# The head cycles of a vision tower's tokenizer: order of the second half's work, and the place of the reciprocal-root estimate

## The chip, the cores and the metric

The kernel runs on 1 core of one Trainium2 chip. The metric is the time of one execution on the device in microseconds (us). TensorE is called PE (its weight loads PEld), VectorE DVE, ScalarE ACT, GpSimd POOL, SyncE SP.

## The reference

The tower is a Fourier neural operator over 128 images of 64 x 64 pixels with 32 channels, then an attention layer and a feed-forward layer over its tokens. Both later parts are left as they are by the change. What the tokenizer computes:

```python
h = layer_norm(x @ fc0_w + fc0_b, ln0_g, ln0_b)          # 3 -> 32 channels
for i in range(4):
    x1 = spectral_conv(h, w1[i], w2[i])    # rfft2, 12x12 modes mixed, irfft2
    x2 = einsum('bchw,oc->bohw', h, conv_w[i]) + conv_b[i]
    h = layer_norm(x1 + x2, ln_g[i], ln_b[i])
    if i < 3:
        h = gelu(h)
h = gelu(h @ fc1_w + fc1_b)                # 32 -> 128
h = gelu(h @ fc2_w + fc2_b)                # 128 -> 64
h = h @ fc3_w + fc3_b                      # 64 -> 1, a token of each pixel
```

The layer norm is over the 32 channels: mean by centred weights, the variance as a sum of squares, then the reciprocal root. The last three lines are called the head here.

## The kernel before, in words

A unit u is a group of four images at one stage k (0 is the first norm, 1 to 4 are the Fourier layers), its 32 channels x 4 images on the 128 partitions. A block of 40 units takes eight groups, in two batches b of four groups g, through the five stages; four blocks make 160 cycles (`CYCLES`), and `stage(u)` gives k = u % 40 // 8 with b and g. So of each block of 40 cycles the last eight start units of stage 4, and their heads run one cycle later: head cycles are those with u % 40 = 33 to 39 and 0 (u > 0), 32 in all. Each engine has its own loop over u, written out by hand, and the engines meet only by semaphores (`need(engine, semaphore, count)`); an engine works strictly in its written order.

In cycle u, PE does for unit u the convolution (`pointwise`, L437, or L442 at stage 0) and the inverse DFT along y (`inverse_y`, L454) into banks 0 to 3 of PSUM, each in two halves w; between the halves `spread` (L473) brings the reciprocal root of unit u-1 to all channels, from the tile `rstd`. `variance` (L551) sums the squares of unit u into bank 0, first half w=0 from POOL's squares (`xsq`, POOL L829), second half w=1 from ACT's (`hturn`, `square`, L852). `inverse_x` (L542) is the inverse DFT along x of unit u+1 into banks 2 and 3, in two halves, each followed by DVE's transpose `turn_z` (L741) into `zturn`; the second half waits for the first transpose. It is absent where unit u+1 has stage 0 (u % 40 = 39 and 0).

In a head cycle PE also runs `hidden(u-1, n)`, the first layer (L566, 32 to 128, eight steps n into banks 4 to 7), `second` (L578, eight steps into banks 2 and 3, the last into 4 and 5) and `third` (L590, four steps into banks 1 and 6). `hidden` 0 and 1 stand in the middle of the cycle, the rest in `head`, in the order second 0, hidden 2, second 1, hidden 3, second 2, third 0, ...; third 3 falls into the next cycle. ACT's `gelu_one` (L887, two instructions a step, into `xsq`) follows `hidden`, its `gelu_two` (L897, into `hturn`) follows `second`. `second` j waits for gelu_one j and gelu_two j-1; second 0 also for both transposes, as it writes their banks. Since the tiles are shared, gelu_one 1 overwrites POOL's squares and gelu_two 0 overwrites ACT's.

ACT's other work in a cycle: `copy_out` (L841, twice, frees the banks of the convolution), `final` (L858, norm's scale and bias, and the Gelu at stages 1 to 3), `mix_copy` (L864), `spectrum` (L876), and `estimate` (L868), which reads bank 0 and writes a first reciprocal root to `rstd`. It needs another function table than Gelu; a load (ACT_TABLE_LOAD) stands ahead of it, and a one-element Gelu into the tile `warm` (L923) behind it, so that Gelu's table comes back early. DVE's `statistics` (L746 to L758) are five instructions that refine `rstd`; the first of them is the last reader of bank 0, and `pointwise(u+1, 0)` waits for it (`need(pe, st_done, NST * (u - 1) + 1)` in terms of its own u), `spread` for all five. DVE's `scale` (L688) multiplies h by the spread root; `token_start` and `token_end` (L765, L771) take the third layer's sums out of banks 1 and 6. `pointwise(u+1, 0)` waits for `token_start` too. Weight mixing (`mix` on PE, L496; copies of its results by DVE L710 and ACT L864; the next product waits for the copy before it) falls in the cycles u % 40 = 33 and 34 among the head cycles.

Of the kernel before, what the change touches and what calls it, by code (L numbers as in the profile page):

```python
# [31 lines left out]
LAYERS = 4  # L32
# [107 lines left out]
CYCLES = NIMG // (2 * BI) * 40  # L140
# [3 lines left out]
def stage(u):  # L144

    n = u % 40
    return n // 8, n // 4 % 2, n % 4
# [7 lines left out]
def inverses(u):  # L155

    return u // 40 * 32 + max(u % 40 - 8, 0)


def heads(u):  # L160

    return u // 40 * 8 + max(u % 40 - 32, 0)


def mixing(u):


    n = u % 40 - 6
    return u // 40 * 8 + n // 4 if u < FINAL and n >= 0 and n % 4 == 0 and n < 32 else None
# [20 lines left out]
def tokenizer(nc, ctx, a, tokens):  # L190
# [7 lines left out]
    def need(engine, semaphore, count):  # L198

        if count > 0:  # L200
            engine.wait_ge(semaphore, count)
# [212 lines left out]
    def _(pe):  # L414
# [139 lines left out]
        def hidden(u, n):  # L554
            k, b, g = stage(u)
            hi = heads(u)
            if n == 0:
                need(pe, h_done, 2 * u + 1)
                need(pe, z_done, 4 * u + 4)
            else:  # L560
                need(pe, h_done, 2 * u + 2)
                need(pe, m1_done, (hi * NSTEP + n) * 2)
            x4, w, ip = n // 4, n // 2 % 2, n % 2
            for q in range(4):
                rows = slice(32 * q, 32 * q + 32)
                m = mm(ps[:, 4 + q, :], f1[rows, :], h[b][rows, g, 2 * ip + x4, w, :], start=True, stop=True)  # L566
            m.then_inc(m1_mm, 1)
# [35 lines left out]
        for u in range(CYCLES + 1):  # L603
            now, last = u < CYCLES, u >= 1
            turning = last and stage(u - 1)[0] < LAYERS
            following = u + 1 < CYCLES and stage(u + 1)[0] > 0
            m, first = mixing(u), mixing(u + 1)
            if now:
                pointwise(u, 0)
                if stage(u)[0]:  # L610
                    inverse_y(u, 0)
            if u >= 2 and stage(u - 2)[0] == LAYERS:
                third(u - 2, 3)
            if last:
                for j in range(4):
                    spread(u - 1, j)
            if now:
                pointwise(u, 1)
                if stage(u)[0]:
                    inverse_y(u, 1)  # L620
            if turning:
                forward_y(u - 1, 0)
            elif last:
                hidden(u - 1, 0)
            if first is not None:
                mix(u, first, 0, 0)
            elif m is not None:
                mix(u, m, 1, 1)
            if following:
                inverse_x(u + 1, 0)  # L630
            if turning:
                forward_y(u - 1, 1)
            elif last:
                hidden(u - 1, 1)
            if first is not None:
                mix(u, first, 0, 1)
            elif m is not None:
                mix(u, m, 2, 0)
            if now:
                variance(u, 0)  # L640
                variance(u, 1)
            if following:
                inverse_x(u + 1, 1)
            if first is not None:
                mix(u, first, 1, 0)
            elif m is not None:
                mix(u, m, 2, 1)
            if turning:
                forward_x(u - 1)
            elif last:  # L650
                head(u - 1)
# [3 lines left out]
    def _(dve):  # L655
# [79 lines left out]
        def turn_z(u, oh):  # L735


            ii = inverses(u)
            need(dve, ix_mm, 2 * ii + oh + 1)
            need(dve, y_mm, 2 * u)  # L740
            v.transpose(zt[:, :, oh, :, :],  # L741
                        ps[:, 2:4, :].rearrange("p i (n c) -> p i c n", c=16)).then_inc(zt_done, 1)
# [18 lines left out]
        def token_start(u):  # L761
            hi = heads(u)
            need(dve, m3_mm, 4 * hi + 3)
            need(dve, tok_out, 4 * 16 * hi)
            v.tensor_scalar(tok[:], ps[:, 1, :], b3[:, 0:1], None, ALU.add).then_inc(m3_cp, 1)  # L765
# [7 lines left out]
        for u in range(CYCLES + 1):  # L773
            now, last = u < CYCLES, u >= 1
            if u >= 2 and stage(u - 2)[0] == LAYERS:
                token_end(u - 2)
            turning = last and stage(u - 1)[0] < LAYERS
            following = u + 1 < CYCLES and stage(u + 1)[0] > 0
            m, first = mixing(u), mixing(u + 1)
            if last:  # L780
                for j in range(4):
                    scale(u - 1, j)
            if m is not None and fresh(m):
                centred(m, 6)
                centred(m, 7)
            if turning:
                turn_h(u - 1, 0)
                turn_h(u - 1, 1)
            if first is not None:
                if fresh(first):  # L790
                    for i in range(4):
                        centred(first, i)
                mix_copy(first, 0, 0)
            elif m is not None:
                mix_copy(m, 1, 1)
                if fresh(m):
                    centred(m, 8)
                    centred(m, 9)
            if following:
                turn_z(u + 1, 0)  # L800
            if turning:
                turn_x(u - 1)
            if first is not None:
                mix_copy(first, 0, 1)
                if fresh(first):
                    centred(first, 4)
                    centred(first, 5)
            elif m is not None:
                mix_copy(m, 2, 0)
                if fresh(m):  # L810
                    centred(m, 10)
                    centred(m, 11)
            if following:
                turn_z(u + 1, 1)
            if now:
                statistics(u)
            if last and not turning:
                token_start(u - 1)
        token_end(CYCLES - 1)

    @block.gpsimd
# [10 lines left out]
    def _(act):  # L832
# [33 lines left out]
        def estimate(u):  # L866
            need(act, var_mm, 2 * u + 2)
            s.activation(rstd[:], ps[:, 0, :], ACT.Abs_reciprocal_sqrt, bias=epst[:, 0:1]).then_inc(rs_done, 1)  # L868
# [10 lines left out]
        def gelu_one(u, n):  # L879
            hi = heads(u)  # L880
            need(act, m1_mm, hi * NSTEP + n + 1)
            if n == 0:
                need(act, fx_mm, forwards(u))
            for x5 in range(2):
                if n >= 2:
                    need(act, m2_mm, (hi * NSTEP + n - 2) * 2 + x5 + 1)
                s.activation(g1[:, n % 2, x5, :], ps[:, 4 + 2 * x5:6 + 2 * x5, :].rearrange("p a n -> p (a n)"),  # L887
                             ACT.Gelu, bias=b1[:, 0:1]).then_inc(m1_done, 1)

        def gelu_two(u, j):  # L890
            hi = heads(u)
            need(act, m2_mm, (hi * NSTEP + j) * 2 + 2)
            if j == 0:
                need(act, fy_mm, 2 * forwards(u))
            need(act, m3_mm, 4 * hi + j // 2)
            bank = 2 if j < NSTEP - 1 else 4
            s.activation(g2[:, j % 2, :, :], ps[:, bank:bank + 2, :], ACT.Gelu, bias=b2[:, 0:1]).then_inc(m2_done, 1)  # L897

        def head(u):
            for n in range(1, NSTEP + 1):  # L900
                if n < NSTEP:
                    gelu_one(u, n)
                gelu_two(u, n - 1)

        for u in range(CYCLES + 1):
            now, last = u < CYCLES, u >= 1
            turning = last and stage(u - 1)[0] < LAYERS
            m, first = mixing(u), mixing(u + 1)
            if now:
                copy_out(u, 0)  # L910
            if last:
                final(u - 1, 0)
                final(u - 1, 1)
            if now:
                copy_out(u, 1)
            if last and not turning:
                gelu_one(u - 1, 0)
            if now:
                square(u, 1)
            if now:  # L920
                estimate(u)
                if 0 < stage(u)[0] < LAYERS or last and not turning:
                    s.activation(warm[:], epst[:], ACT.Gelu)  # L923
            if first is not None:
                mix_copy(first, 1, 0)
            elif m is not None:
                mix_copy(m, 2, 1)
            if turning:
                spectrum(u - 1)
            elif last:  # L930
                head(u - 1)
# [716 lines left out]
```

## Time and profile before

| | us |
|---|---|
| median of the 3 runs | 5022.4 |
| lowest and highest of them | 5020.88, 13644.08 |
| profiled execution | 5026.5 |
| its span, first to last instruction | 5024.7 |
| PE busy | 4225.0 (84%) |
| ACT busy | 3174.7 (63%) |
| DVE busy | 2918.1 (58%) |
| POOL busy | 686.7 (14%) |
| mean granted clock of PE, share of full | 0.844 |

The highest run stands alone at more than twice the others; the median is near the profiled execution. The profile is of one execution, and instructions are timed in it from the span's start. Neither engine's busy share says what the time depends on: matmuls are pipelined and their ends modelled, so starts are compared with starts. A timeline row shows in brackets how long the engine stood idle before it and what ended that. Where one row stands for several instructions of a kind, "x8" counts them, and the engine's next row starts when they are issued.

### The profile page before, as it was taken

Reading aid. Unit: us, or ns where it says so; the run is one execution under the profiler, and the core shown is the slowest. Engines: PE = TensorE matmul, PEld = TensorE weight load, DVE = VectorE, ACT = ScalarE, POOL = GpSimd, SP = SyncE. Lnnn points to the kernel's source line nnn. Section 1 sums busy time; section 2 is a strip of 40 time slices with the busy share of each in tenths; the row PEclk is TensorE's granted clock in tenths of the full one; section 3 lists DMA queues with packets and bytes.
Section 4 is the critical chain, followed back from the end, with each engine's and each line's share of the span. In section 5 each row is a group of like instructions: output and inputs, shape, how many; then the busy total and the mean of one; then the engine's idle time right before and its main releaser. Section 6 shows DMA issues by size and latency. Waiting matters only on the chain. (4 is left out here: it accounts for less than half of the span.)

```text
span 5024.7 us, 195721 instructions
## 1 busy us (share of the span) xinstructions
PE 4225.0 (84%) x92010; PEld 1950.5 (39%) x92010; DVE 2918.1 (58%) x2761; ACT 3174.7 (63%) x2479; POOL 686.7 (14%) x230
## 2 busy tenths in 40 slices
PE   6778787888888888888888888888888888888788
PEld 2344444222344444222344444222344444322466
DVE  6787877221777776221777776221777777221366
ACT  5455465777656666877666566777656566777344
POOL 1111111000111111000111111000111111000133
PEclk8678788999788888999788888999778888988677
DMA  2434334100233333100233333100233333100321
GB/s 55 134 116 116 120 91 128 46 10 5 71 95 104 113 95 100 49 10 5 71 95 111 107 93 102 46 10 5 71 95 105 111 95 96 38 6 2 97 50 29
DMA packets 372450, 364.31 MB, mean 73 GB/s; under 512 B 240830, under 2 KB 307774, under 8 KB 370238
## 3 DMA queue, kind: packets, MB, share of 16 engines
q1 hardware_dynamic: 371646, 351.78, 24.5%
q8 instruction: 725, 11.88, 1.0%
q14 instruction: 79, 0.65, 0.0%
HBM read 244.73 MB, written 106.95 MB: 70 GB/s over the span
## 5 line engine op out<-in xcount | busy, mean ns | idle before, releaser
L829 POOL TENSOR_TENSOR xsq<-h 128x2048 f32<-128x2048 f32 x160 | 576.0, 3600 | 3988.6 <-ACT h L841 3988.6
L841 ACT ACTIVATE h<-ps,cb 128x2048 f32<-128x2048 f32 x320 | 631.6, 1974 | 514.6 <-PE ps L454 470.5
L688 DVE TENSOR_TENSOR h<-ps,h 128x1024 f32<-128x1024 f32 x640 | 738.2, 1215 | 226.7 <-PE ps L473 226.7
L858 ACT ACTIVATE h<-h,bet,gam 128x2048 f32<-128x2048 f32 x320 | 670.5, 2095 | 217.2 <-DVE h L688 217.2
L454 PEld LDWEIGHTS ps<-idft_y,zturn 28*64 28x64 f32 x32768 | 540.9, 193 | 382.7 <-issue 382.6
L454 PE MATMUL ps<-idft_y,zturn 28*64 28x64 f32 x32768 | 590.3, 298 | 66.3 <-issue 65.8
L578 PE MATMUL ps<-xsq,f 128*64 128x512 f32 x2048 | 502.2, 611 | 80.8 <-ACT hturn L897 55.8
L887 ACT ACTIVATE xsq<-ps,b 128x1024 f32<-128x1024 f32 x512 | 541.5, 1109 | 37.7 <-PE ps L566 36.9
L473 PE MATMUL ps<-rstd,selb 32*128 32x512 bf16 x1280 | 283.1, 472 | 299.0 <-DVE h L688 261.5
L741 DVE STREAM_TRANSPOSE zturn<-ps 128x1024 f32<-128x1024 f32 x256 | 319.8, 1249 | 348.4 <-PE ps L542 348.4
L765 DVE TENSOR_SCALAR tok<-ps,b 128x512 f32<-128x512 f32 x32 | 24.0, 751 | 700.2 <-PE ps L590 700.2
L437 PE MATMUL ps<-h,conv 32*32 32x512 f32 x8192 | 405.8, 799 | 28.9 <-DVE newt L746 26.2
L566 PE MATMUL ps<-h,f 32*128 32x512 f32 x2048 | 328.8, 712 | 98.5 <-ACT xsq L887 96.7
L868 ACT ACTIVATE rstd<-ps,epst 128x512 f32<-128x512 f32 x160 | 109.9, 687 | 454.3 <-PE ps L551 453.6
L732 DVE STREAM_TRANSPOSE xsq<-ps 128x2048 f32<-128x2048 f32 x128 | 296.2, 2314 | 150.5 <-PE ps L507 150.5
L897 ACT ACTIVATE hturn<-ps,b 128x1024 f32<-128x1024 f32 x256 | 285.1, 1114 | 149.8 <-PE ps L590 78.2
L852 ACT ACTIVATE hturn<-h 128x2048 f32<-128x2048 f32 x160 | 307.0, 1919 | 111.3 <-PE ps L507 111.3
L507 PE MATMUL ps<-hturn,dft_y 32*32 32x256 f32 x8192 | 325.9, 610 | 36.7 <-DVE hturn L724 29.7
L507 PE MATMUL ps<-xsq,dft_y 32*32 32x256 f32 x8192 | 303.5, 601 | 0.2 <-issue 0.2
L724 DVE STREAM_TRANSPOSE xsq<-h 128x2048 f32<-128x2048 f32 x128 | 295.7, 2310 | 0.0
L724 DVE STREAM_TRANSPOSE hturn<-h 128x2048 f32<-128x2048 f32 x128 | 294.4, 2300 | 0.0
L578 PEld LDWEIGHTS ps<-xsq,f 128*64 128x64 f32 x2048 | 125.2, 137 | 424.8 <-ACT hturn L897 235.3
(151 smaller groups left out, 4730.6 us busy)
## 6 DMA issues: line engine op xcount, KB each, us to landing
mix_w<-scr_w SPq DMA_DIRECT2D x336, 384.0 KB, 4.3
scr_x<-xs SPq DMA_DIRECT2D x128, 288.0 KB, 3.7
xm<-scr_x SPq DMA_DIRECT2D x512, 72.0 KB, 2.2
scr_y<-ym SPq DMA_DIRECT2D x96, 384.0 KB, 4.7
yx<-scr_y SPq DMA_DIRECT2D x512, 72.0 KB
mix_w<-in_l_mix SPq DMA_DIRECT2D x48, 384.0 KB, 4.5
scr_w<-mix_w SPq DMA_DIRECT2D x48, 384.0 KB, 2.7
scr_p<-pos_s SPq DMA_DIRECT2D x8, 1024.0 KB, 3.9
```

Of the source, the lines that this page charges most:

```text
L437: mm(ps[part:part + 32, a // 2 + a % 2 * 2, :], conv[rows, k - 1, :], h[b][rows, g, c, w, :], start=True, stop=False)
L454: m = mm(ps[64 * p:64 * p + 64, r, S * x:S * x + S], zt[rows, :, :, :, 16 * p + 8 * w + x].rearrange("p a b c -> p (a b c)"), idft_y[rows, ...
L507: m = mm(ps[32 * cq:32 * cq + 32, 4 + quad, 256 * ip:256 * ip + 256], dft_y[32 * quad:32 * quad + 32, yh, :], ht_two[ip][32 * quad:32 * qu ...
L566: m = mm(ps[:, 4 + q, :], f1[rows, :], h[b][rows, g, 2 * ip + x4, w, :], start=True, stop=True)
L578: m = mm(ps[64 * i:64 * i + 64, x5 + (2 if j < NSTEP - 1 else 4), :], f2[:], g1[:, j % 2, x5, CH * i:CH * i + CH], start=True, stop=True)
L688: v.tensor_tensor(hv, ps[:, 4 + 2 * (j % 2):6 + 2 * (j % 2), :], hv, ALU.mult).then_inc(z_done, 1)
L724: v.transpose(ht_two[ip].rearrange("p a b c -> p (a b c)"), h[b][:, g, 2 * ip:2 * ip + 2].rearrange("p a w n -> p (a w n)")).then_inc(ht_d ...
L741: v.transpose(zt[:, :, oh, :, :], ps[:, 2:4, :].rearrange("p i (n c) -> p i c n", c=16)).then_inc(zt_done, 1)
L829: nc.gpsimd.tensor_tensor(sq, hv, hv, ALU.mult).then_inc(sq_half, 1)
L841: s.activation(h[b][:, g, :, w, :], ps[:, 0:4, :], ACT.Identity, bias=cb[:, k:k + 1]).then_inc(y_cp, 1)
L858: s.activation(hv, hv, ACT.Gelu if 0 < k < LAYERS else ACT.Identity, bias=bet[:, k:k + 1], scale=gam[:, k:k + 1]).then_inc(h_done, 1)
L887: s.activation(g1[:, n % 2, x5, :], ps[:, 4 + 2 * x5:6 + 2 * x5, :].rearrange("p a n -> p (a n)"), ACT.Gelu, bias=b1[:, 0:1]).then_inc(m1_ ...
```

## The change

In head cycles (`last and not turning` in the loops) three orders change, and one condition.

- PE: variance w=0, hidden 1, inverse_x's second half, variance w=1, instead of hidden 1, variance w=0, variance w=1, inverse_x's second half. Where mixing stands between them, its second and third pieces now come behind all four.
- ACT: the estimate of unit u leaves its place behind `square` and stands in `head(u-1)` between gelu_two 6 and gelu_two 7. The table loads around it move along. The warming Gelu goes with it.
- DVE: `token_start` stands ahead of `statistics`.
- The warming Gelu behind an estimate in a cycle that turns (the cycles without a head) now also stands at stage 4, which is u % 40 = 32.

```diff
@@ PE's loop
             if turning:
                 forward_y(u - 1, 1)
             elif last:
+                if now:
+                    variance(u, 0)
                 hidden(u - 1, 1)
+                if following:
+                    inverse_x(u + 1, 1)
+                if now:
+                    variance(u, 1)
...
-            if now:
+            if now and (turning or not last):
                 variance(u, 0)
                 variance(u, 1)
-            if following:
+            if following and (turning or not last):
                 inverse_x(u + 1, 1)
@@ DVE's loop
+            if last and not turning:
+                token_start(u - 1)
             if now:
                 statistics(u)
-            if last and not turning:
-                token_start(u - 1)
@@ ACT's head(u)
             for n in range(1, NSTEP + 1):
                 if n < NSTEP:
                     gelu_one(u, n)
+                elif u + 1 < CYCLES:
+                    estimate(u + 1)
                 gelu_two(u, n - 1)
@@ ACT's loop
-            if now:
+            if now and (turning or not last):
                 estimate(u)
-                if 0 < stage(u)[0] < LAYERS or last and not turning:
+                if 0 < stage(u)[0]:
                     s.activation(warm[:], epst[:], ACT.Gelu)
```

PE in a head cycle without mixing, before the change, from the second first-layer product to the first second-layer product (`f` are the layers' weights, `ones_w` the summing weights, `idft_x` the inverse along x; line numbers are those of the kernel before):

```order
L566 MATMUL ps<-h,f 128x512 [waits m1_done,h_done]
L566 MATMUL ps<-h,f 128x512 x3
L551 MATMUL ps<-xsq,ones_w 32x512 [waits sq_half,y_cp]
L551 MATMUL ps<-xsq,ones_w 32x512 x3
L551 MATMUL ps<-hturn,ones_w 32x512 [waits sq_done]
L551 MATMUL ps<-hturn,ones_w 32x512 x3
L542 MATMUL ps<-yx,idft_x 64x192 [waits zt_done]
L542 MATMUL ps<-yx,idft_x 64x192 x7
L578 MATMUL ps<-xsq,f 64x512 [waits m1_done,zt_done]
```

The same place now:

```order
L551 MATMUL ps<-xsq,ones_w 32x512 [waits sq_half,y_cp]
L551 MATMUL ps<-xsq,ones_w 32x512 x3
L566 MATMUL ps<-h,f 128x512 [waits m1_done,h_done]
L566 MATMUL ps<-h,f 128x512 x3
L542 MATMUL ps<-yx,idft_x 64x192 [waits zt_done]
L542 MATMUL ps<-yx,idft_x 64x192 x7
L551 MATMUL ps<-hturn,ones_w 32x512 [waits sq_done]
L551 MATMUL ps<-hturn,ones_w 32x512 x3
L578 MATMUL ps<-xsq,f 64x512 [waits m1_done,zt_done]
```

The first half of the sums moved ahead of the first-layer product, the second half behind the inverse along x. Now ACT at the end of the head, in the kernel after the change, from the last two steps of the head to the next unit's copies (L893 is gelu_one, L903 gelu_two, L874 the estimate, L847 copy_out, L864 final by the new numbers):

```order
L893 ACTIVATE xsq<-ps,b 128x1024 [waits m2_mm,m1_mm]
L893 ACTIVATE xsq<-ps,b 128x1024 [waits m2_mm]
L903 ACTIVATE hturn<-ps,b 128x1024 [waits m3_mm,m2_mm]
L874 ACT_TABLE_LOAD
L874 ACTIVATE rstd<-ps,epst 128x512 [waits var_mm]
L903 ACT_TABLE_LOAD [waits m3_mm]
L903 ACTIVATE hturn<-ps,b 128x1024 [waits m2_mm]
L847 ACTIVATE h<-ps,cb 128x4x512 [waits y_mm]
```

Before, the two L897 stood next to each other here, and load, estimate, load and warming Gelu stood behind the square, in the kernel before:

```order
L852 ACTIVATE hturn<-h 128x2048 [waits fy_mm,m3_mm,var_mm,y_cp]
L868 ACT_TABLE_LOAD
L868 ACTIVATE rstd<-ps,epst 128x512 [waits var_mm]
L923 ACT_TABLE_LOAD
L923 ACTIVATE warm<-epst 128x1
L887 ACTIVATE xsq<-ps,b 128x1024 [waits m1_mm]
```

Four instructions of ACT have gone from behind the square; three of them stand ahead of the last Gelu now, and the Gelu's table is loaded without the warming instruction.

## Rows read from the trace of the kernel before

**Rows 1.** Windows of head cycles: start:end, us, busy each engine, PEclk, DMA, GB/s.

```profile
861.28:1212.85 351.57, 294.78 (x3860) 99.75 (x3860) 82.72 (x92) 272.25 (x234) 25.20 (x7) 0.93 0.10 28
1016.30:1022.70 6.40, 6.09 (x170) 2.93 (x168) 1.72 (x2) 5.73 (x4) 1.13 (x1) 0.55 0.17 36
1122.60:1131.90 9.30, 5.74 (x64) 2.06 (x64) 2.52 (x3) 9.11 (x8) 0.00 (x0) 1.00 0.01 2
```

**Rows 2.** Timeline of ACT, block cycle 36: start us, us, line, [idle before, releaser].

```profile
1005.52 1.11 ACT L897 ACTIVATE hturn<-ps,b 128x1024 f32<-128x1024 f32 x1 [0.81 <-PE ps L590]
...
1008.68 1.11 ACT L897 ACTIVATE hturn<-ps,b 128x1024 f32<-128x1024 f32 x1 [2.04 <-PE ps L578]
...
1011.79 1.97 ACT L841 ACTIVATE h<-ps,cb 128x2048 f32<-128x2048 f32 x1 [2.00 <-PE ps L454]
...
1024.52 1.92 ACT L852 ACTIVATE hturn<-h 128x2048 f32<-128x2048 f32 x1
...
1026.45 1.28 ACT L868 ACT_TABLE_LOAD   x1
...
1029.50 0.69 ACT L868 ACTIVATE rstd<-ps,epst 128x512 f32<-128x512 f32 x1 [1.76 <-PE ps L551]
...
1030.20 1.28 ACT L923 ACT_TABLE_LOAD   x1
...
1031.61 2.10 ACT L887 ACTIVATE xsq<-ps,b 128x1024 f32<-128x1024 f32 x2
```

**Rows 3.** Timeline of PE, the same cycle.

```profile
1006.69 1.94 PE L578 MATMUL ps<-xsq,f 128*64 128x512 f32 x8 [1.30 <-ACT hturn L897]
...
1008.56 1.14 PE L437 MATMUL ps<-h,conv 32*32 32x512 f32 x32
...
1016.36 2.01 PE L437 MATMUL ps<-h,conv 32*32 32x512 f32 x32
...
1022.77 0.88 PE L542 MATMUL ps<-yx,idft_x 48*64 48x192 f32 x16 [0.39 <-ACT h L841]
...
1024.78 1.52 PE L566 MATMUL ps<-h,f 32*128 32x512 f32 x8 [1.13 <-ACT xsq L887]
...
1026.23 1.94 PE L551 MATMUL ps<-xsq,ones_w 128*32 128x512 f32 x8
...
1027.94 1.48 PE L551 MATMUL ps<-hturn,ones_w 128*32 128x512 f32 x8
...
1029.35 0.88 PE L542 MATMUL ps<-yx,idft_x 48*64 48x192 f32 x16
...
1031.60 1.94 PE L578 MATMUL ps<-xsq,f 128*64 128x512 f32 x8 [1.37 <-DVE zturn L741]
...
1033.85 1.14 PE L566 MATMUL ps<-h,f 32*128 32x512 f32 x8 [0.31 <-ACT xsq L887]
```

**Rows 4.** Timeline of DVE, the same cycle.

```profile
1030.30 1.25 DVE L741 STREAM_TRANSPOSE zturn<-ps 128x1024 f32<-128x1024 f32 x1 [5.34 <-PE ps L542]
...
1031.47 0.65 DVE L746 SCALAR_TENSOR_TENSOR newt<-ps,rstd 128x512 f32<-128x512 f32 x1
...
1034.40 0.75 DVE L758 SCALAR_TENSOR_TENSOR rstd<-newt,minus 128x512 f32<-128x512 bf16 x1
```

**Rows 5.** Timeline of PE, block cycle 38.

```profile
1127.82 1.07 PE L551 MATMUL ps<-xsq,ones_w 128*32 128x512 f32 x8
...
1129.68 0.88 PE L542 MATMUL ps<-yx,idft_x 48*64 48x192 f32 x16
```

**Rows 6.** Timeline of PE, block cycle 39.

```profile
1175.22 1.77 PE L566 MATMUL ps<-h,f 32*128 32x512 f32 x8 [3.74 <-ACT xsq L887]
...
1184.29 1.14 PE L566 MATMUL ps<-h,f 32*128 32x512 f32 x8 [2.56 <-ACT xsq L887]
```

**Rows 7.** Timeline of ACT, block cycle 33, with weight mixing.

```profile
870.78 1.28 ACT L887 ACT_TABLE_LOAD   x1
...
880.36 0.47 ACT L864 ACTIVATE ym<-ps 128x384 f32<-128x384 f32 x1
```

## The prediction, made before the changed kernel was run

> **What bounds the kernel now.** I read the page's span first, then the stretches of the head cycles by window, then each engine's timeline through one head cycle. A cycle u starts unit u (convolution, inverse DFT, sums) and, in 32 of 160 cycles, runs the head of unit u-1: eight first-layer products (L566), eight second-layer products (L578), four third-layer products (L590) on PE, with two Gelus of ACT between them. The seven cycles from 861 to 1213 us take 351.57 us, 50.2 us each [rows 1], so the 32 cost about 1,600 of the span's 5,024.7 us. In them neither PE nor ACT is full (294.78 and 272.25 of 351.57 us [rows 1]): the time is a chain that goes back and forth between them, so a row matters only where something waits for it.
>
> Two places of that chain concern the change. The first is the start of the head. After the square at 1024.52 ACT has nothing but a table load (1.28 us, from 1026.45), a wait of 1.76 us for PE's sums L551, the root estimate (0.69 us), a second load (1.28 us) and a warming instruction; only at 1031.61 comes the second Gelu of the first layer, whose product L566 was issued at 1024.78 [rows 2, 3]. PE is just as late: sums at 1026.23 and 1027.94, inverse along x at 1029.35, then 1.37 us of waiting for DVE's transpose (1030.30, 1.25 us) until the first second-layer product at 1031.60 [rows 3, 4]. The second place is the end of the head: ACT waits 2.04 us before its last Gelu (1008.68) and 2.00 us before the copy of the next unit (1011.79) [rows 2], while PE runs the last second-layer product at 1006.69, the convolution of the next unit at 1008.56 and its inverse along y [rows 3]. ACT has 4.04 us to spare there, PE nothing.
>
> **The change part by part.** (1) ACT's estimate with both loads and the warming instruction leaves the start of the head. The second Gelu of the first layer then waits only for its product and the square: it can begin at about 1026.6 instead of 1031.61. Yet the chain doesn't gain these 5 us, since the Gelu behind it waits for PE's first second-layer product.
>
> (2) PE: the sums' first half moves ahead of the second L566, where PE waits for ACT anyway; the second half moves behind the inverse along x, where PE waits for DVE's transpose anyway. In cycle 38, where PE is quick, the two halves take 1129.68 - 1127.82 = 1.86 us [rows 5]; that time leaves the way to the transpose, and the transpose (1.25 us plus 0.1 us of handing over) covers the second half (0.97 to 1.41 us). In cycle 36 they take 1029.35 - 1026.23 = 3.12 us, but the first half (1.71 us, 1027.94 - 1026.23) would start when the inverse ends at 1023.65 and end at 1025.36, 0.58 us after L566 started before: 2.54 us are won [rows 3]. Behind it the third L566 waited 0.31 us for ACT's Gelu (1033.85 [rows 3]), which is now early: another 0.31 us. From there the loop runs as before.
>
> (3) The tail: the estimate stands between the last two second-layer Gelus. The Gelu before it starts at 1005.52 and takes 1.11 us, so to 1006.63; load to 1007.92, estimate to 1008.62, load to 1009.92, last Gelu to 1011.05, all before the copy at 1011.79 [rows 2]: ACT's spare time hides it, with 0.7 us left. But the next unit's convolution overwrites bank 0, where the sums are, and so waits for the first DVE step of the statistics, which waits for the estimate: 1008.62 + 0.03 + 0.69 (0.65 where it follows another instruction [rows 4]) + 0.05 = 1009.39 instead of 1008.56. This new wait of 0.83 us is on the path: behind it on PE stand the inverse along y and all of the next cycle, and the copy comes at 1012.62. The five DVE steps take 3.7 us (1031.47 to 1034.40 + 0.75 [rows 4]), so to about 1012.4; the spreading product that needs the last comes after 1013.4. So they stay hidden by 1 us. The token copy put ahead of them waits only for third-layer products that ended before; it costs nothing, and behind the statistics it would have held up the same convolution.
>
> (4) The warming instruction now also follows the estimate of unit 32 of each block. The table load of 1.28 us ahead of that head's first Gelu (870.78 [rows 7]) goes; in the cycle before, ACT waits for PE behind the estimate and hides it.
>
> The Trainium skill (ScalarE: Activation LUTs, "What ACT_TABLE_LOAD costs") puts a switch of tables at 1283 ns for the load and some 1380 ns of draining, about 2.66 us, which speaks against a place with 4.04 us to spare. The row shows the load at 1.28 us, as the page says, but no draining: the load at 1026.45 starts 0.01 us after the square, the one at 1030.20 starts 0.01 us after the estimate, and the next Gelu stands 1.41 us behind it with the warming instruction between [rows 2]. By the page the tail would lose 1.38 us more a cycle; by the rows it doesn't.
>
> **The sum.** The kinds of head cycles, u counted in its block of 40:
> - u = 35 to 38, 16 cycles: by the timeline ten are like cycle 36 (PE slow in the sums) and six like cycle 38. 10 x (2.54 + 0.31 - 0.83) + 6 x (1.86 + 0.31 - 0.83) = 20.2 + 8.0 = 28.2 us.
> - u = 33 and 34, with weight mixing in them, 4 cycles each. Now ACT's copy of a mixing product stands before the second Gelu, and that product waits on PE for a DVE copy of the one before it; in the old order the sums and the inverse covered that copy. In cycle 33 I count the mixing product at 878.3 and the ACT copy (880.36 before [rows 7]) at 879.4: 1.0 us won, mostly by part (4), less 0.83. In cycle 34 it comes 0.25 us later than before, and 0.83 on top. 4 x 0.2 - 4 x 1.1 = -3.6 us.
> - u = 39 and u = 0 of the next block, no inverse along x, 7 cycles. Here PE was early and the third L566 waited 2.56 us for ACT, until 1184.29 [rows 6]. Now: second L566 at 1175.22, to 1176.92; second half of the sums (about 1.2 us) to 1178.1; first second-layer product (1.9 us) to 1180.0 and the third L566 at once: 4.3 us won, ACT's Gelu being done by 1179.2. 7 x 4.3 - 6 x 0.83 = 25.1 us; the last of them is followed by a head with no new unit, where spreading waits for all five steps, 1.6 us: 23.5 us.
> - The last head has no estimate in it: 0.
>
> 28.2 - 3.6 + 23.5 = 48.1 us. The profiled execution took 5026.5 us, so it would take 4978; the median of the runs, 5022.4, is 4 us less: **4974 us**. The attention and feed-forward part after 4,650 us is untouched.
>
> Bounds: of (2) between nothing (if the loop behind takes the early start back) and the 5 us by which ACT's Gelu is earlier; I take the PE rows, as they are the way that is last. Of the new wait between 0.83 us and, with slow PE rows around it, about 2.7 us. Of (4) between 0 and 1.3 us for four cycles.
>
> **The rivals.**
> A, slower: the new idle time falls on PE, just ahead of a stretch where it idles anyway. The granted clock was 0.55 from 1016.3 to 1022.7 us, a mix of 1.2 and 2.4 GHz, behind the waits for DVE, and 1.00 in cycle 38 from 1122.6 [rows 1]. Should the 0.83 us bring the lower level already in the tail, then the convolution costs 0.87 us more (2.01 against 1.14 [rows 3]), the third-layer product 0.8 (as L551, 1.94 against 1.07 [rows 3, 5], same shape), the inverse along y 0.2: 1.9 us in 31 cycles is 59, and the six quick cycles lose 1 us each: 4974 + 65 = 5039 us. It decides from 48 / 31 = 1.55 us a cycle. Against it: the wait of 1.30 us before the last second-layer product (1006.69) has the convolution behind it at 1.14 us, quick [rows 3].
> B: a switch of tables costs ACT twice its load row when both neighbours are wide activations. Then the estimate ends 1.28 us later: 31 x 1.28 = 40, 5014 us. Against it: the 0.01 us gaps [rows 2]. By the page of the Trainium skill named above it would be 31 x 1.38 = 43 us.
> C: the head loop is paced by something that the early start doesn't shift, so of the 16 cycles nothing stays: 4974 + 16 x 2.6 = 5016 us. Against it: PE's gaps of the loop all end with ACT and ACT's with PE, each at the same distance in every head.
> D, better: less idling at the start keeps the ten slow cycles at 2.4 GHz: about 1 us each, 4964 us.
>
> **How the numbers follow.** The forecast gets 0.74, D 0.10, A 0.06, B 0.06, C 0.04. The errors of the sum are some 0.7 us in 31 cycles, 22 us: range 4952 to 4998; A, B and C (0.16) lie beyond it. Two per cent, about what a measurement of this kernel can tell from no change, is 100 us: faster than 4922 needs twice the gain, 0.02; slower than 5123 needs more than A's price twice over, 0.01; the rest 0.97.
>
> **What would show it.** ACT's second first-layer Gelu about 5 us nearer to the square, and a wait of some 2 us behind it for L578; the first second-layer product 7.4 to 8.4 us after the unit's second copy (9.3 to 11.3 now); in the tail load, estimate, load and Gelu without gaps, the convolution 0.8 us later behind DVE's first step; head cycles without mixing 1.3 to 2 us shorter, u = 39 and 0 about 3.5 us shorter, u = 34 about 1 us longer. I am wrong if a gap of over 0.5 us stands beside the loads in the tail, if the convolution there takes 2 us, or if the loop from the third L566 to the last second-layer product takes longer than now.

## The result, and the profile after

The changed kernel takes 4965.6 us (median of 4 runs, 4959.9 to 4984.3). The median of the kernel before is 5032.7 us with the one run of 13,644 us among its four and 5022.4 us without it, and the ratio goes by the latter. It is 0.989, 95% interval 0.986 to 0.991: 1.1% less, or 57 us. The time lies inside the range of 4952 to 4998, 8 us below the forecast of 4974 and next to the 4964 of rival D. The profiled execution took 4959.9 us. The page's first rows, the span and the busy time of each engine:

```profile
span 4958.0 us, 195694 instructions
...
PE 4190.1 (85%) x92010; PEld 1942.8 (39%) x92010; DVE 2921.9 (59%) x2761; ACT 3172.5 (64%) x2452; POOL 686.9 (14%) x230
```

PE does the same 92,010 products and is busy 35 us less (16 and 29 us less in two further profiles of the changed kernel): it ran more of them at its higher clock. The seven cycles u = 33 to 39 of the first block, which took 351.57 us at a granted clock of 0.93 [rows 1], now, in the same columns:

```profile
855.39:1191.85 336.46, 286.12 (x3860) 97.94 (x3860) 82.32 (x91) 270.10 (x226) 25.21 (x7) 0.96 0.10 29
```

That is 336.46 us and a clock of 0.96. ACT in cycles 35 and 36, the rows that answer to [rows 2] (L903 is the Gelu of the second layer, L893 that of the first, L874 the estimate, L858 the square, L847 the copy):

```profile
996.62 1.11 ACT L903 ACTIVATE hturn<-ps,b 128x1024 f32<-128x1024 f32 x1 [0.81 <-PE ps L590]
...
997.75 1.28 ACT L874 ACT_TABLE_LOAD   x1
...
999.04 0.69 ACT L874 ACTIVATE rstd<-ps,epst 128x512 f32<-128x512 f32 x1
...
999.75 1.28 ACT L903 ACT_TABLE_LOAD   x1
...
1001.04 1.11 ACT L903 ACTIVATE hturn<-ps,b 128x1024 f32<-128x1024 f32 x1
...
1004.60 1.97 ACT L847 ACTIVATE h<-ps,cb 128x2048 f32<-128x2048 f32 x1 [2.44 <-PE ps L454]
...
1016.72 1.92 ACT L858 ACTIVATE hturn<-h 128x2048 f32<-128x2048 f32 x1
...
1018.52 2.13 ACT L893 ACTIVATE xsq<-ps,b 128x1024 f32<-128x1024 f32 x2
...
1022.29 1.11 ACT L903 ACTIVATE hturn<-ps,b 128x1024 f32<-128x1024 f32 x1 [1.65 <-PE ps L578]
```

In the tail load, estimate, load and Gelu follow each other with gaps of 0.01 to 0.02 us, and the Gelu ends at 1002.15, ahead of the copy at 1004.60, which still waits for PE. At the start of the head the first-layer Gelu (1018.52) stands 1.80 us behind the square's start (1016.72); it stood 7.09 us behind it before. Then ACT waits 1.65 us for PE. So ACT is no longer last there. PE in the same cycle, against [rows 3]:

```profile
997.78 1.94 PE L578 MATMUL ps<-xsq,f 128*64 128x512 f32 x8 [1.29 <-ACT hturn L903]
...
1000.51 1.15 PE L437 MATMUL ps<-h,conv 32*32 32x512 f32 x32 [0.79 <-DVE newt L752]
...
1014.97 0.88 PE L542 MATMUL ps<-yx,idft_x 48*64 48x192 f32 x16 [1.08 <-ACT h L847]
...
1015.78 1.06 PE L551 MATMUL ps<-xsq,ones_w 128*32 128x512 f32 x8
...
1016.98 1.14 PE L566 MATMUL ps<-h,f 32*128 32x512 f32 x8
...
1018.05 0.88 PE L542 MATMUL ps<-yx,idft_x 48*64 48x192 f32 x16
...
1018.87 1.06 PE L551 MATMUL ps<-hturn,ones_w 128*32 128x512 f32 x8
...
1020.31 1.94 PE L578 MATMUL ps<-xsq,f 128*64 128x512 f32 x8 [0.38 <-DVE zturn L747]
...
1022.17 1.14 PE L566 MATMUL ps<-h,f 32*128 32x512 f32 x8
```

The first half of the sums (1015.78) fills the gap ahead of the second L566, whose row shows no wait any more. The inverse along x follows at 1018.05, the second half of the sums runs beside DVE's transpose, and of the wait for the transpose 0.38 us are left where 1.37 were. The third L566 (1022.17) follows without a wait. In the tail the convolution (1000.51) waits 0.79 us. This tail is one of three that lose more: the copy comes 6.82 us behind the last second-layer product, where it was 5.10 before [rows 2, 3] and is 5.97 in most tails of the changed kernel. The 0.85 us between lie in the inverse along y, which starts at 1001.59 and stops on the way for 0.45 us in which the profile shows nothing that it waits for. For what the convolution waits DVE's rows tell:

```profile
999.76 0.69 DVE L752 SCALAR_TENSOR_TENSOR newt<-ps,rstd 128x512 f32<-128x512 f32 x1 [2.46 <-ACT rstd L874]
...
1002.73 0.75 DVE L764 SCALAR_TENSOR_TENSOR rstd<-newt,minus 128x512 f32<-128x512 bf16 x1
```

The first step of the statistics starts 0.03 us behind the estimate and takes 0.69 us. The fifth ends at 1003.48, two us before the spreading product. The forecast had 0.83 us for this wait; it is 0.79.

The time by kind of cycle, from the starts of the first copy of each cycle in the profiled executions (mean us of a cycle):

| u % 40 | before | after | difference, all of them | forecast |
|---|---|---|---|---|
| 33 and 34 (8 cycles, mixing) | 50.28 | 50.75 | +3.8 | +3.6 |
| 35 to 38 (16) | 50.05 | 47.69 | -37.7 | -28.2 |
| 39 and 0 (6) | 50.1 | 45.9 | -25.3 | -20.8 |
| the last two, sum of both | 93.4 | 88.3 | -5.1 | -2.7 |
| heads together | | | -64.3 | -48.1 |

Elsewhere the two executions differ by -8.7 us in the cycles without a head, where nothing changed but the warming instruction at u % 40 = 32, and by +6.3 us in the attention part, where nothing changed. In two further profiles of the same changed kernel the cycles without a head stand at +4.0 and +1.8 us against the kernel before, and in three of the experiments at +14 to +16. So 10 to 15 us of any difference between two executions can lie there, and the experiments below are read by their head cycles as well as by their time.

### The profile page after: what moved, and what is told of

It reads as the page before. It is cut to its first block and busy times, and to the rows that moved or that the text cites. A ratio compares the mean times of both kernels' runs of the same rounds, so it can differ in the third digit from the quotient of the medians.

```text
span 4958.0 us, 195694 instructions
## 1 busy us (share of the span) xinstructions
PE 4190.1 (85%) x92010; PEld 1942.8 (39%) x92010; DVE 2921.9 (59%) x2761; ACT 3172.5 (64%) x2452; POOL 686.9 (14%) x230
## 5 line engine op out<-in xcount | busy, mean ns | idle before, releaser
L847 ACT ACTIVATE h<-ps,cb 128x2048 f32<-128x2048 f32 x320 | 631.8, 1974 | 492.4 <-PE ps L454 451.2
L864 ACT ACTIVATE h<-h,bet,gam 128x2048 f32<-128x2048 f32 x320 | 670.5, 2095 | 219.0 <-DVE h L694 219.0
L893 ACT ACTIVATE xsq<-ps,b 128x1024 f32<-128x1024 f32 x512 | 542.3, 1112 | 28.6 <-PE ps L566 28.4
L578 PE MATMUL ps<-xsq,f 128*64 128x512 f32 x2048 | 497.0, 606 | 66.0 <-ACT hturn L903 55.8
L874 ACT ACTIVATE rstd<-ps,epst 128x512 f32<-128x512 f32 x160 | 110.0, 687 | 419.6 <-PE ps L551 419.3
L858 ACT ACTIVATE hturn<-h 128x2048 f32<-128x2048 f32 x160 | 307.1, 1919 | 108.1 <-PE ps L507 108.1
L903 ACT ACTIVATE hturn<-ps,b 128x1024 f32<-128x1024 f32 x256 | 285.4, 1115 | 116.6 <-PE ps L590 78.1
L566 PE MATMUL ps<-h,f 32*128 32x512 f32 x2048 | 303.7, 662 | 37.4 <-ACT xsq L893 33.5
L496 PE MATMUL ps<-mix_w,xm 128*32 128x64 f32 x9216 | 220.4, 248 | 87.1 <-DVE mix_w L711 52.9
```

Of the source, the lines that this page charges most:

```text
L578: m = mm(ps[64 * i:64 * i + 64, x5 + (2 if j < NSTEP - 1 else 4), :], f2[:], g1[:, j % 2, x5, CH * i:CH * i + CH], start=True, stop=True)
L847: s.activation(h[b][:, g, :, w, :], ps[:, 0:4, :], ACT.Identity, bias=cb[:, k:k + 1]).then_inc(y_cp, 1)
L858: s.activation(sq_two[w], h[b][:, g, :, w, :], ACT.Square).then_inc(sq_done, 1)
L864: s.activation(hv, hv, ACT.Gelu if 0 < k < LAYERS else ACT.Identity, bias=bet[:, k:k + 1], scale=gam[:, k:k + 1]).then_inc(h_done, 1)
```

## The experiments

All ratios are to the kernel before on the same chip. They were run on three chips: the parts alone and the warming instruction on one, PE's first move and the second run of the fastest kernel on another, the rest on a third. The changed kernel itself ran again on the first two of these, not on the third. Head cycles are compared in the profiles, one execution of each kernel, and stand against the profile of the kernel before; the last two cycles are left out.

**One part at a time.** First ACT's and DVE's moves without PE's, as edits of the changed kernel:

```diff
             elif last:
-                if now:
-                    variance(u, 0)
                 hidden(u - 1, 1)
-                if following:
-                    inverse_x(u + 1, 1)
-                if now:
-                    variance(u, 1)
...
-            if now and (turning or not last):
+            if now:
                 variance(u, 0)
                 variance(u, 1)
...
+            if n == 1 and u + 1 < CYCLES:
+                need(act, var_mm, 2 * (u + 1) + 1)
```

> ACT's and DVE's part of the change alone; PE keeps the old order (sums behind the second first-layer product, both halves together, then the inverse along x). One wait is added: the second first-layer Gelu waits for the first half of the sums, which read the tile that it writes. Theory (PE is last at the start of the head): in the 16 cycles 35 to 38 the first second-layer product comes where it came before, 0.3 us are won behind it and 0.83 us lost in the tail, +8 us in all; in the 7 cycles without an inverse along x 2.6 us each are won, less the tail, -12 us; mixing cycles about -1; sum -4 us against the kernel before. Rival (ACT is last, the loads and the estimate were what cost): most of the 64 us of the changed kernel's heads are here, -45 us or more.

Measured: 5034.6 us, ratio 0.9998 (0.9978 to 1.0019). Head cycles +0.8 us together, of these 35 to 38 +13.7. PE in one of them:

```profile
1025.31 0.88 PE L542 MATMUL ps<-yx,idft_x 48*64 48x192 f32 x16
...
1027.57 1.94 PE L578 MATMUL ps<-xsq,f 128*64 128x512 f32 x8 [1.37 <-DVE zturn L741]
...
1029.43 1.14 PE L566 MATMUL ps<-h,f 32*128 32x512 f32 x8
```

```profile
1024.65 2.12 ACT L889 ACTIVATE xsq<-ps,b 128x1024 f32<-128x1024 f32 x2 [0.61 <-PE ps L551]
```

The first second-layer product waits for the transpose as long as before (1.37 us). ACT's second Gelu had started at 1024.65, 2.9 us ahead of it (0.01 us behind it in the kernel before), and nothing came of it; so the added wait for the sums (0.61 us) isn't on the path either. The rival falls: taking loads and estimate away does not shorten the start of the head while PE keeps its order.

Then PE's order without the move of the estimate, as edits of the kernel before:

```diff
             elif last:
+                if now:
+                    variance(u, 0)
                 hidden(u - 1, 1)
+                if following:
+                    inverse_x(u + 1, 1)
+                if now:
+                    variance(u, 1)
```

(with the common calls limited to the other cycles, as in the change; ACT and DVE are those of the kernel before).

> PE's new order alone; the estimate stays behind the square, DVE's order too. Theory: the first second-layer product comes 2 to 3 us earlier, but ACT's second first-layer Gelu still stands behind load, estimate and load and is now last: the third first-layer product gains only 0.15 to 0.4 us in cycles 35 to 38 (-5 us), 1.7 us in each of the 7 cycles without an inverse along x (-12 us), and the mixing cycles lose 0.3 us each (+2): -15 us. No tail wait. Rival (the PE order alone carries the gain): -40 us or more, and then the tail's new wait only costs.

Measured: 5024.0 us, ratio 0.9975 (0.9959 to 0.9992); head cycles -18.9 us, of these 35 to 38 -8.9. PE, and below it ACT:

```profile
1025.58 1.94 PE L578 MATMUL ps<-xsq,f 128*64 128x512 f32 x8 [0.38 <-DVE zturn L747]
...
1029.62 1.14 PE L566 MATMUL ps<-h,f 32*128 32x512 f32 x8 [2.11 <-ACT xsq L893]
```

```profile
1025.97 1.28 ACT L929 ACT_TABLE_LOAD   x1
...
1027.37 2.10 ACT L893 ACTIVATE xsq<-ps,b 128x1024 f32<-128x1024 f32 x2
```

PE's product now comes first, at 1025.58, but the third L566 waits 2.11 us for ACT, which loads the table until 1027.25 and starts its Gelu at 1027.37. Either part alone makes the other engine last. Their head cycles sum to +0.8 - 18.9 = -18 us, with both it is -59.3. The difference is made in cycles 35 to 38: +13.7 and -8.9 us alone, -37.7 together; there the gain is in the pair. In the six cycles 39 and 0 both parts gain alone (-12.4 and -8.2 us against -25.3 together) and nearly add up.

**How much each of PE's moves does.** The second half of the sums back ahead of the inverse:

```diff
                 hidden(u - 1, 1)
-                if following:
-                    inverse_x(u + 1, 1)
                 if now:
                     variance(u, 1)
+                if following:
+                    inverse_x(u + 1, 1)
```

> The changed kernel with only the first of PE's two moves: first half of the sums ahead of the second first-layer product, but the second half ahead of the inverse along x again. Theory: the second half must wait for the square (some 0.6 us) and then takes 0.9 us ahead of the inverse, so transpose and first second-layer product come 1.6 us later, 16 cycles, +25 us against the changed kernel, cycles 35 to 38 at 48.7 us; the other head cycles but the mixing ones stay. PE's clock stays high in the sums, as the first move is what closes the gap ahead of them. Rival (the second move keeps the clock high): at least half of the sixteen show the first half of the sums at 1.94 us again.

Measured: 5000.6 us, ratio 0.9953 (0.9936 to 0.9971), against 0.9877 for the changed kernel beside it. Head cycles 25.2 us above that kernel's, 24.3 of them in 35 to 38, most cycles at 48.7 to 49.5 us. PE:

```profile
1025.19 1.14 PE L566 MATMUL ps<-h,f 32*128 32x512 f32 x8
...
1026.89 1.06 PE L551 MATMUL ps<-hturn,ones_w 128*32 128x512 f32 x8 [0.56 <-ACT hturn L858]
...
1027.89 0.88 PE L542 MATMUL ps<-yx,idft_x 48*64 48x192 f32 x16
...
1030.14 1.94 PE L578 MATMUL ps<-xsq,f 128*64 128x512 f32 x8 [1.37 <-DVE zturn L747]
```

The 0.56 us of waiting for the square and the full 1.37 us for the transpose are back. So the second move is worth 1.5 us a cycle by the times of the cycles and 1.6 by these rows, as expected. The sums' first half took 1.93 us in only 2 of the 16 cycles, so the rival falls: the higher clock in the sums belongs to the first move.

**The tail's wait.** A copy of bank 0 on DVE, while it idles, frees the bank for the next unit:

```diff
+        def hold(u):
+            need(dve, var_mm, 2 * u + 2)
+            need(dve, st_done, NST * u)
+            v.tensor_copy(newt[:], ps[:, 0, :]).then_inc(vr_held, 1)
...
+            if held(u):
+                hold(u)
             if last and not turning:
                 token_start(u - 1)
...
-                need(pe, st_done, NST * (u - 1) + 1)
+                if held(u - 1):
+                    need(pe, vr_held, heads(u - 1))
+                else:
+                    need(pe, st_done, NST * (u - 1) + 1)
```

(`held` is true in head cycles; there `estimate` and the first step of the statistics read `newt`).

> The changed kernel, in head cycles with one DVE copy more (bank 0 to the tile newt, 128x512, about 0.75 us, where DVE idles behind the second transpose); estimate and statistics read the copy, and the next unit's convolution waits for the copy instead of the statistics. Theory (the 0.8 us in the tail is the bank's wait and nothing else): the convolution follows the last second-layer product at once, each of 31 cycles is 0.83 us shorter, -26 us against the changed kernel; the five steps end 0.3 us before spreading needs them. Rival (ACT's tail or spreading is last next): the copy of the next unit or the spreading product waits instead, less than 10 us are won.

Measured: 4955.0 us, ratio 0.9841 (0.9817 to 0.9865), whose interval just overlaps those of the changed kernel on other chips (0.9856 to 0.9912 in all); head cycles -78.9 us, against -54.7 to -59.3 in three profiles of the changed kernel. The head cycles decide. PE in the tail, then ACT's copy:

```profile
1001.97 1.94 PE L586 MATMUL ps<-xsq,f 128*64 128x512 f32 x8 [1.29 <-ACT hturn L921]
...
1003.84 1.14 PE L445 MATMUL ps<-h,conv 32*32 32x512 f32 x32
...
1007.96 0.40 PE L481 MATMUL ps<-rstd,selb 32*128 32x512 bf16 x2
```

```profile
1005.26 1.11 ACT L921 ACTIVATE hturn<-ps,b 128x1024 f32<-128x1024 f32 x1
...
1007.07 1.97 ACT L862 ACTIVATE h<-ps,cb 128x2048 f32<-128x2048 f32 x1 [0.69 <-PE ps L462]
```

The convolution follows the last second-layer product at once, 1.87 us behind its start as in [rows 3]; neither the spreading product nor the copy waits for anything new in this tail. (In the six tails ahead of u % 40 = 0 and 1 the copy still comes 4.3 us behind that product, 3.9 before and 4.7 in the changed kernel, so there only half is given back.) The wait was the bank's, and it cost about what its row says: 20 to 24 us in these 30 cycles, where 25 were expected.

**The mixing cycles.** The old PE order where `mixing(u)` or `mixing(u + 1)` is not None:

```diff
+            plain = m is None and first is None
...
-                if now:
+                if now and plain:
                     variance(u, 0)
                 hidden(u - 1, 1)
-                if following:
+                if following and plain:
                     inverse_x(u + 1, 1)
...
-            if now and (turning or not last):
+            if now and not (last and not turning and plain):
```

> The changed kernel, but PE keeps the old order in the cycles with weight mixing (u % 40 = 33, 34). Theory (the new order uncovers DVE's copy between two mixing products): cycles 34 fall from 51.1 to about 50.5 us and cycles 33 by 0.3 us or less, -3 us in all. Rival (cycle 34 is longer for the tail wait alone): nothing changes.

Measured: 4970.4 us, ratio 0.9877 (0.9853 to 0.9900), which alone doesn't tell it from the changed kernel. By the profile cycle 33 fell from 50.35 to 49.59 us in the mean of four and cycle 34 from 51.14 to 50.82, 4.3 us in the eight. The sum is about as expected, but not its parts: cycle 33 gained more than the 0.3 us counted and cycle 34 less than the 0.6. In the changed kernel the row that it mends is the last mixing product, here of cycle 34 (it has the same wait in cycle 33):

```profile
921.64 0.99 PE L496 MATMUL ps<-mix_w,xm 128*32 128x64 f32 x48
...
923.31 1.06 PE L496 MATMUL ps<-mix_w,xm 128*32 128x64 f32 x48 [0.68 <-DVE ym L716]
```

The 0.68 us are DVE's copy between the two, which the sums and the inverse had covered. With the old order this product has no wait.

> e4 and e5 together. Theory: -29 us against the changed kernel, ratio to the kernel before about 0.981 on the same chip. Rival: the gains overlap, as both shorten the same cycles, and it equals e4.

Measured twice: 4938.0 us, ratio 0.9810 (0.9787 to 0.9832), head cycles -86.6 us; and, beside the changed kernel on one chip:

> The changed kernel once more, beside the next two on the same chip: ratio 0.989 to the kernel before.

> e6 again, beside the changed kernel on the same chip. Theory: heads 27 to 31 us shorter than in the changed kernel, 0.6% below it. Rival: what lay between them before was the chip, and they agree within 0.3%.

4945.5 against 4966.9 us, ratios 0.9853 (0.9826 to 0.9880) and 0.9877 (0.9856 to 0.9898); head cycles -82.8 against -54.7 us. The 28 us in the heads are the sum of the two parts, as expected. Of the time 21 us arrive in the medians, 0.4%, and in this pair the intervals overlap; so 0.4% is not shown by time there. The interval of the earlier run lies clear below all three of the changed kernel's, though on another chip. It is the fastest of the kernels here by both medians.

**The place of the estimate.** Behind the last Gelu instead of ahead of it:

```diff
             for n in range(1, NSTEP + 1):
                 if n < NSTEP:
                     gelu_one(u, n)
-                elif u + 1 < CYCLES:
-                    estimate(u + 1)
                 gelu_two(u, n - 1)
+            if u + 1 < CYCLES:
+                estimate(u + 1)
+                s.activation(warm[:], epst[:], ACT.Gelu)
```

> The changed kernel with the estimate, and the warming instruction again, behind the last second-layer Gelu instead of ahead of it. Theory (the place before it was worth ACT's idle time): estimate ends about 3.1 us later, the convolution with it, 31 x 3.1 = +97 us against the changed kernel, slower than the kernel before. Rival (PE's tail has room): under +30 us.

Measured: 5107.4 us, ratio 1.0147 (1.0109 to 1.0186), head cycles 134 us above the changed kernel's, 4.5 us each (130 us against each of its two further profiles). PE in the tail, and the window behind it:

```profile
1014.80 1.39 PE L437 MATMUL ps<-h,conv 32*32 32x512 f32 x32 [3.94 <-DVE newt L752]
...
1018.89 1.94 PE L590 MATMUL ps<-hturn,f 128*32 128x512 f32 x8
...
1020.76 0.61 PE L473 MATMUL ps<-rstd,selb 32*128 32x512 bf16 x2
```

```profile
1016.00:1024.40 8.40, 6.85 (x157) 2.86 (x144) 5.20 (x7) 2.48 (x2) 3.30 (x1) 0.50 0.03 9
```

The convolution waits 3.94 us instead of 0.79, the 3.15 expected. The rest goes with the clock: behind this wait the granted clock is 0.50, 1.2 GHz, from 1016 to 1024.4 us, the convolution itself takes 1.39 us here and up to 2.02 in other cycles (1.15 in the changed kernel), and the third-layer product 1.94 us (1.06 there). This is the mechanism of rival A, shown here at a wait of 3.9 us and absent at 0.8.

**The warming instruction at u % 40 = 32** taken away (`if 0 < stage(u)[0] < LAYERS`).

> The changed kernel without the warming instruction at u % 40 = 32. Theory: a table load of 1.28 us comes back ahead of the first Gelu of cycle 33, behind which PE's second first-layer product waits: cycle 33 is 1.3 us longer, 4 of them, +5 us against the changed kernel. Rival: the load is hidden there, cycle 33 stays at 50.4 us.

Measured: 4987.7 us, ratio 0.9901 (0.9877 to 0.9925), no difference by time. Cycle 33 took 50.83 us instead of 50.35 in the mean of four, each between 50.81 and 50.87. That is 0.48 us, a good third of the expected 1.3, as PE tells:

```profile
878.03 1.06 PE L551 MATMUL ps<-xsq,ones_w 128*32 128x512 f32 x8
...
879.54 1.14 PE L566 MATMUL ps<-h,f 32*128 32x512 f32 x8 [0.45 <-ACT xsq L893]
```

The load is there, but the second L566 waits only 0.45 us for it: in the new order the first half of the sums runs meanwhile.

> The changed kernel again, as a yardstick on the same chip: ratio 0.987 to the kernel before, head cycles 35 to 38 at 47.1 us where PE's clock is high.

Measured: 4981.7 us, ratio 0.9895 (0.9879 to 0.9910); head cycles -55.3 us. Cycles 35 to 38 took 47.1 us at best and 48.0 in the mean.

## Why the prediction was right, and where its terms were off

The sign and the chain were right, and the size nearly: 4965.6 us against 4974 forecast, a gain of 57 us where the sum had 48. The time is that of rival D (4964), for a reason that the second and third points below give. By the profiles the heads gained 64.3 us, 16 more than summed; that the medians differ by only 9 from the sum is in part luck, as the rest of the execution varies by 10 us and more.

- Part (1), ACT leaves the chain at the start of the head and PE is last there: shown by the rows, and by the run of ACT's part alone, which gains nothing.
- Part (2), the two moves of PE: 1.86 us in quick cycles plus 0.31 behind, as counted. The first second-layer product stands 7.45 us behind the second copy (7.4 forecast, 9.30 before in a quick cycle).
- The count in part (2) was off. The sum kept ten of sixteen cycles at the slow rows of cycle 36 (1.71 us for half the sums). In the changed kernel none of the sixteen shows them, in the two further profiles 2 and 1. This was rival D, given 0.10, and it came about beside the forecast: -37.7, -33.1 and -34.1 us in the three profiles where the sum had -28.2. Its cause lies in the first move: with it alone slow sums are in 2 of 16 cycles, with PE's whole order and the old ACT in 1, with the old PE order and the new ACT in 9. The move takes away PE's wait ahead of the second L566, 1.13 us in [rows 3]. But that wait alone doesn't make the sums slow: before the change the six quick cycles had it too (1.13 to 1.32 us). Whether its end counts, or that the sums now stand in another place, no run separates.
- Part (3), the tail: 0.79 us against 0.83; on the path, shown by the run that removes it. By the copy most tails are 0.87 us longer. What the sum lacked is the further stop in the inverse along y: ahead of u = 36, 76 and 116 it costs 0.9 to 1.3 us each, 3 us in all. Every profile of a kernel with the 0.79 us wait has it in these three tails, and none of the kernel before, of PE's part alone or of those with the copy by DVE; why it comes there stays open. ACT's work there fits with the 1.28 us loads and no draining.
- Part (4): the sum had 1.0 us won in cycle 33, mostly by the table load. ACT's copy of the mixing product ahead of the second Gelu did come 0.98 us sooner behind the unit's second copy, but by the run without the warming instruction only 0.5 of it is the load; the rest comes with PE's order, which runs the sums while the load goes on.
- Mixing cycles: +3.8 us against +3.6. The loss was put at DVE's copy between two mixing products, and its wait of 0.68 us is there. The old PE order gives back 4.3 us; the other loss is the tail's 0.79 us a cycle.
- Cycles 39 and 0: 4.2 us won each where 3.5 were counted. The term was mis-sized. In cycle 39 of the first block the third L566 stands 8.69 us behind the second copy (13.17 before), 4.5 us won where 4.3 were counted: the second L566 took 1.14 us and not 1.77, but behind it the sums now wait 0.56 us for the square, which the sum had not. In cycle 40 it is 8.86 us against 14.00, 5.1 us won; the forecast took cycle 39's rows for both.
- The last two cycles: 5.1 us won, 2.7 counted. Half of the excess is the third L566, 5.5 us earlier and not 4.3 (sums at 1.94 us before, at 1.07 now). The rest is the wait for all five steps, which cost 1.3 us and not 1.6, and quicker products in the last head (3.06 against 3.68 us for the first L578).
- Rival A did not come (0.79 us of idling left the tail at a granted clock of 1.00, below) but its mechanism exists; B falls with the gaps of 0.01 to 0.02 us beside the loads. C falls with the loop: from the third L566 to the next copy it takes 28.7 us in 15 of the 16 cycles before and 29.6 in 12 of 16 after, and the 0.9 us more are the tail's; the other four have 30.2 to 30.8 with the stop in the tail. The Trainium skill (ScalarE: Activation LUTs, "What ACT_TABLE_LOAD costs") adds some 1380 ns of draining to the 1283 ns of each load; this trace agrees with the load, 1.28 us, and shows no draining.

The window of the changed kernel from the last second-layer product to the copy:

```profile
997.78:1004.60 6.82, 5.58 (x172) 3.08 (x176) 3.58 (x5) 4.34 (x4) 0.00 (x0) 1.00 0.01 4
```

## What to carry to other kernels

Where two engines hand a chain to and fro, read at each meeting point how much earlier the one could be if the other were not there; if both are nearly equally late, only moving both pays, and a trial of either alone misleads (in cycles 35 to 38 here +13.7 and -8.9 us alone, -37.7 together). Put work that nobody needs yet into another engine's waits, but look at which buffer it keeps alive: the estimate was hidden on ACT and still cost 0.8 us a cycle on PE, since the bank with its input had to stay. A copy out of the bank by an idle engine gave that back.

## What the runs showed of the hardware that was not expected

What a short wait of PE costs can't be read from its length alone. Behind a stretch with three waits for DVE, and with a further gap of 0.5 to 1.3 us ahead of the second L566, the sums ran at half speed in 10 of 16 cycles and at full speed in 6; without that gap they were slow in 0 to 2. The convolution right behind the three waits stays slow in many cycles: it took 2.01 us in 10 of 16 before and in 7 after, and the clock of that stretch was 0.55 before [rows 1] and 0.73 after (1009.11 to 1015.51 us). A wait of 0.79 us after a dense stretch left the granted clock at 1.00, one of 3.94 us at the same place was followed by 0.50 for the next 8 us and turned an expected loss of 3.1 us a cycle into 4.5. Why single cycles of the changed kernel still fall back (u = 78 at 50.68 us in one profile, u = 38 at 50.67 in another, where the median is 47.7) stays open in part: in both the sums ran at half speed once more (1.93 us for the first half).
